# Turning two tensors by VectorE and transfers instead of TensorE, and narrowing some products to strips of 32 columns

## The diff under test

- The convolved image gets its bias in the image's own layout (one VectorE pass over the image before the convolution is added). Its two halves are then turned by VectorE in squares of 32 x 32, and 16 transfers of 256 pieces of 128 bytes place the squares into the token layout. VectorE waits for them in group 46.
- The mixed tokens are turned the same way by VectorE, and 16 transfers of 128-byte pieces place the squares straight into the output.
- The four transposing jobs of an image (tokens, image) go from TensorE; the last expert job moves from group 0 of the next step to group 63, key jobs to groups 40 and 42.
- The products of experts, expert biases and the MLP's hidden layer are each made as four products of 32 columns, the shape that the sums have.

```diff
-    jobs = [(0, "tail", "expert", 7, 1)]
-    jobs += [(1 + n, "finish", "combine", 1, n) for n in range(2)]
+    jobs = [(1 + n, "finish", "combine", 1, n) for n in range(2)]
     jobs += [(4 + n, "conv", "conv", 0, n) for n in range(8)]
-    jobs += [(3, "tail", "image", 1, 0)]
     jobs += [(12, "finish", "features", 0, 0)]
     jobs += [(13 + 8 * i + j, "finish", "hidden", i, j) for i in range(2) for j in range(CHUNKS)]
     jobs += [(17 + 8 * i + n, "finish", "project", i, n) for i in range(2) for n in range(4)]
     jobs += [(29 + n, "conv", "conv", 1, n) for n in range(7)]
     jobs += [(36 + i, "finish", "turn_tokens", i, 0) for i in range(2)]
     jobs += [(38, "finish", "route", 0, 0)]
-    jobs += [(39 + i, "conv", "tokens", i, 0) for i in range(2)]
-    jobs += [(41 + i, "keys", "key", i, 0) for i in range(2)]
+    jobs += [(40 + 2 * i, "keys", "key", i, 0) for i in range(2)]
     jobs += [(45, "finish", "turn_gates", 0, 0)]
     jobs += [(46 + 3 * i, "finish", "expert_bias", i, 0) for i in range(2)]
     jobs += [(at, "finish", "expert", n // 2, n % 2)
-             for n, at in enumerate((43, 44, 47, 48, 52, 53, 54, 55, 56, 57, 58, 59, 61, 62, 63))]
+             for n, at in enumerate((43, 44, 47, 48, 52, 53, 54, 55, 56, 57, 58, 59, 60, 61, 62, 63))]
     jobs += [(50 + n, "attend", "combine", 0, n) for n in range(2)]
-    jobs += [(60, "finish", "image", 0, 0)]
     return sorted(jobs, key=lambda job: job[0])
...
-        bias_conv = sb("bias_conv", [128, C])
+        bias_conv = sb("bias_conv", [C, 1])
...
+        layer0_turned = scratch[:, 0, :].rearrange("p (b a c) -> p b a c", a=4, c=32)
...
-        image_out = sb("image_out", [C, TOKENS])
+        image_out = sb("image_out", [128, BLOCKS, 4, 32])
...
+            def store_image(at):
+                sp.wait_ge(image_squares, 2 * at + 2)
+                by_square = out[at, :, :].rearrange("(b c) (k a t) -> a c b k t", c=32, a=4, t=32)
+                for a in range(4):
+                    for b in range(4):
+                        sp.dma_start(by_square[a, :, b, :, :],
+                                     image_out[32 * a:32 * (a + 1), :, b, :]).then_inc(image_stored[a], 16)
+            def move_tokens(at, kept):
+                sp.wait_ge(layer0_squares, 2 * at + 2)
+                wait(sp, x2_ready, 2 * (at - UNROLL) + 2)
+                for a in range(4):
+                    for b in range(4):
+                        sp.dma_start(tokens[kept][32 * a:32 * (a + 1), :, 32 * b:32 * (b + 1)],
+                                     layer0_turned[32 * b:32 * (b + 1), :, a, :]).then_inc(tokens_moved[a], 16)
...
             def step_program(step, phase, stages):
                 jobs, base, where = job_counter(step, stages)
-                if "tail" in stages:
-                    sp.wait_ge(job_taken, base + where["image", 1, 0] + 1)
-                    sp.dma_start(out[step + OFFSET["tail"], :, :], image_out[:]).then_inc(image_stored, 16)
+                kept = (phase + OFFSET["conv"]) % UNROLL
                 if "attend" in stages:
 
-                    if "tail" not in stages:
-                        wait(sp, scores_ready, step * PAIRS)
+                    wait(sp, scores_ready, step * PAIRS)
                     sp.wait_ge(spill_done[1], 16 * MOVES * step + 16 * MOVES)
                     move_keys(1)
+                if "tail" in stages:
+                    store_image(step + OFFSET["tail"])
                 if "conv" in stages and ("pre" in stages or "attend" not in stages):
 
                     sp.wait_ge(job_taken, base + where["conv", 1, 6] + 1)
                     sp.dma_start(image[:], x[step + OFFSET["pre"], :, :]).then_inc(image_loaded, 16)
+                if "conv" in stages:
+                    move_tokens(step + OFFSET["conv"], kept)
...
+            def in_strips(to, rows, weights, data, start, stop):
+                for first in range(0, rows, STRIP):
+                    last = nc.tensor.matmul(to[first:first + STRIP, :], weights[:, first:first + STRIP], data,
+                                            start=start, stop=stop)
+                return last
...
-                elif kind in ("tokens", "turn_tokens", "image"):
-                    if kind == "turn_tokens":
-                        pe.wait_ge(normed3_ready, 2 * at + i + 1)
-                    elif kind == "tokens":
-                        taken("conv", i, len(CONV_PARTS[i]) - 2)
-                    else:
-                        pe.wait_ge(mixed_ready, BLOCKS * at + 4 * i + 4)
-                    source = {"turn_tokens": normed3, "image": mixed}
+                elif kind == "turn_tokens":
+                    pe.wait_ge(normed3_ready, 2 * at + i + 1)
                     for n in range(4):
-                        blk = 4 * i + n
-                        piece = layer0[:, 128 * blk:128 * (blk + 1)] if kind == "tokens" else source[kind][:, blk, :]
-                        last = nc.tensor.transpose(to[:, 128 * n:128 * (n + 1)], piece, ident[:])
+                        last = nc.tensor.transpose(to[:, 128 * n:128 * (n + 1)], normed3[:, 4 * i + n, :], ident[:])
...
-                    last = nc.tensor.matmul(to[:, :], w_hidden[:, 128 * j:128 * (j + 1)],
-                                            feature_t[:, i * HALF:(i + 1) * HALF], start=True, stop=True)
+                    last = in_strips(to, 128, w_hidden[:, 128 * j:128 * (j + 1)],
+                                     feature_t[:, i * HALF:(i + 1) * HALF], True, True)
...
-                    last = nc.tensor.matmul(to[:, :], gates_t[:, i, :], bias_expert[:], start=True, stop=True)
+                    last = in_strips(to, 128, gates_t[:, i, :], bias_expert[:], True, True)
                 elif kind == "expert":
                     if i % 4 == 0 and j == 0:
                         pe.wait_ge(normed3_split, 2 * at + (i // 4 + 1))
                     for of_data, of_weight in PAIR_PRODUCTS:
-                        last = nc.tensor.matmul(to[:, :], normed3_halves[:, of_data, 128 * i:128 * (i + 1)],
-                                                w_expert[:, of_weight, j * HALF:(j + 1) * HALF],
-                                                start=(of_data + of_weight == 0), stop=(of_data == 1))
+                        last = in_strips(to, 128, normed3_halves[:, of_data, 128 * i:128 * (i + 1)],
+                                         w_expert[:, of_weight, j * HALF:(j + 1) * HALF],
+                                         of_data + of_weight == 0, of_data == 1)
...
-                if "tail" in stages:
-                    mix(base, where, 7)
...
+                    mix(base, where, 7)
...
+            def bias_image():
+                link(nc.vector.tensor_scalar(image[:], image[:], bias_conv[:], None, ALU.add))
+            def turn_layer0(half):
+                nc.vector.transpose(scratch[:, 0, columns_of(half)], layer0[:, columns_of(half)]) \
+                    .then_inc(layer0_squares, 1)
+            def turn_image(at, half):
+                if half == 0:
+                    for a in range(4):
+                        wait(dve, image_stored[a], 16 * MOVES * at)
+                dve.wait_ge(mixed_ready, BLOCKS * at + 4 * half + 4)
+                nc.vector.transpose(image_out[:, blocks_of(half), :, :].rearrange("p k b t -> p (k b t)"),
+                                    mixed[:, blocks_of(half), :].rearrange("p k c -> p (k c)")).then_inc(image_squares, 1)
...
-                elif kind == "tokens":
-                    taken(nc.vector.tensor_tensor(tokens[kept][:, blocks, :], by_token, everywhere(bias_conv), ALU.add))
...
-                elif kind == "image":
-                    taken(nc.vector.tensor_copy(image_out[:, columns], frm[:, :]))
...
+                    if "tail" in stages and group == 4:
+                        turn_image(step + OFFSET["tail"], 1)
                     if "finish" in stages:
                         if group == 0:
                             divide_sums(finish, 3)
                             turn_context(1)
+                        if group == 60:
+                            turn_image(finish, 0)
...
-                        for part, at in enumerate((13, 14, 15, 16, 17, 17, 18, 19, 20, 20, 23, 24)):
+                        for part, at in enumerate((13, 14, 16, 17, 17, 18, 18, 19, 20, 20, 23, 24)):
...
+                        if group == 10:
+                            bias_image()
+                        if group == 27:
+                            made("conv", 0, len(CONV_PARTS[0]) - 2)
+                            turn_layer0(0)
+                        if group == 37:
+                            made("conv", 1, len(CONV_PARTS[1]) - 2)
+                            turn_layer0(1)
                         for part, at in enumerate((46, 47, 50, 51)):
                             if group == at:
                                 if part == 0:
-                                    made("tokens", 1, 0)
```

(17 more changed lines are left out.)

## The program it belongs to

```python
x = x + _L0_conv_ref(_gn(x), L0_conv_weight, L0_conv_bias)        # 3x3 convolution
t = _to_tokens(x)                                                 # (B, C, 1024) -> (B, 1024, C)
t = t + _L1_attn_ref(_ln_t(t), ...)   # 16 heads of 8, softmax(q q^T / sqrt 8) q, combine, MLP 8 -> 512 -> 128
t = t + _L1_ffn_ref(_ln_t(t), router_w, router_b, expert_w, expert_b)   # 8 experts, the best 2 of a token
x = _from_tokens(t, x)                                            # (B, 1024, C) -> (B, C, 32, 32)
```

## Where the time went without the edit

| | before |
|---|---|
| time, median of 3 runs (us) | 4323.22 (4320.15 to 4323.36) |
| the profiled execution's own time (us) | 4323.36 |
| its span (us) | 4321.5 |
| TensorE (PE) busy (us, share) | 4108.3 (95%) |
| ScalarE (ACT) busy | 3891.4 (90%) |
| VectorE (DVE) busy | 3269.3 (76%) |
| GpSimd (POOL) busy | 1770.1 (41%) |
| chain that ended last, by engine | PE 80%, ACT 11%, DVE 8%, POOL 1%, issue 1% |
| transfers of the main queue (q1) | 79568 packets, 169.24 MB, 12.0% of the time of 16 engines (105 ns a packet of 2.1 KB) |

### Profiler output for the unedited kernel

How to read it: one execution, slowest core, us unless ns; L and a number is a source line. 1 busy time by engine, 2 the same in 40 slices (tenths; PEclk the granted TensorE clock), 3 DMA queues, 4 the chain that set the end, 5 groups by cost and what they waited for, 6 DMA issues and landing times.

```text
span 4321.5 us, 81548 instructions
## 1 busy us (share of the span) xinstructions
PE 4108.3 (95%) x32580; PEld 1308.5 (30%) x32580; DVE 3269.3 (76%) x7789; ACT 3891.4 (90%) x4129; POOL 1770.1 (41%) x2058
## 2 busy tenths in 40 slices
PE   3899999999999999999999999999999999999985
PEld 1233323333323333323333323333323333332222
DVE  7467778787778787777787777787777787777745
ACT  0999999999999999999999999999999999999990
POOL 1125444334444334444334444334444334444324
PEclk7999999999999999999999999999999999999996
DMA  2100111111111111111110111110111110111100
GB/s 69 41 26 35 50 50 37 48 33 36 47 50 40 45 35 36 45 50 42 43 39 31 45 50 44 41 44 27 45 50 46 39 46 24 45 50 44 31 16 10
DMA packets 82235, 175.36 MB, mean 41 GB/s; under 512 B 6288, under 2 KB 7640, under 8 KB 81856
## 3 DMA queue, kind: packets, MB, share of 16 engines
q1 hardware_dynamic: 79568, 169.24, 12.0%
q10 hardware_dynamic: 2288, 0.92, 0.1%
HBM read 86.18 MB, written 83.89 MB: 39 GB/s over the span
## 4 chain that ended last, share of the span: by engine, by line
PE 80%; ACT 11%; DVE 8%; POOL 1%; issue 1%; DMA 0%; SPq 0%; DVEq 0%; POOLq 0%
PE sums_acc L475 37%; PE scores L455 13%; ACT probs L635 11%; PE bank L502 9%; PE bank L566 8%; PE bank L550 6%; PE bank L516 2%; PE bank L528 2%; DVE hidden L1070 1%; DVE sums L1011 1%; DVE normed_of L866 1%; DVE scratch L900 1%; PE bank L522 1%; DVE scratch L896 1%; DVE scratch L898 1%
## 5 line engine op out<-in xcount | busy, mean ns | idle before, releaser
L635 ACT ACTIVATE probs<-scores 128x1024 f32<-128x1024 f32 x4096 | 3889.7, 1036 | 317.7 <-PE scores L455 259.2
L475 PE MATMUL sums_acc<-probs,values 128*32 128x512 f32 x16384 | 2097.8, 602 | 35.1 <-DVE sums L1011 34.8
L455 PE MATMUL scores<-queries,keys 32*128 32x512 f16 x8192 | 808.6, 385 | 56.5 <-ACT probs L635 41.1
L687 POOL TENSOR_TENSOR hidden<-hidden 128x512 f32<-128x512 f32 x256 | 340.9, 1332 | 935.2 <-DVE x L1082 705.3
L475 PEld LDWEIGHTS sums_acc<-probs,values 128*32 128x32 f32 x16384 | 365.9, 108 | 659.1 <-issue 584.5
L1085 DVE TENSOR_TENSOR hidden<-bank,gates_unscaled 128x512 f32<-128x512 f32 x499 | 342.6, 687 | 275.9 <-PE bank L566 251.7
L660 POOL TENSOR_TENSOR variance<-token_stats,eps 128x4 f32<-128x4 f32 x256 | 90.0, 351 | 1072.9 <-DVE token_stats L858 1072.9
L455 PEld LDWEIGHTS scores<-queries,keys 32*128 32x128 f16 x8192 | 206.0, 91 | 926.9 <-ACT probs L635 593.8
L502 PE MATMUL bank<-padded,w_conv 128*128 128x512 f16 x1674 | 416.0, 388 | 17.5 <-DVE padded L849 17.5
L566 PE MATMUL bank<-w_expert,normed 128*128 128x512 f16 x1497 | 410.2, 383 | 2.8 <-DVE hidden L1085 2.8
L662 POOL TENSOR_TENSOR rstd<-variance,minus_half 128x4 f32<-128x4 f32 x256 | 262.3, 1025 | 20.1
(11 more groups left out here) (209 smaller groups left out, 3964.5 us busy)
## 6 DMA issues: line engine op xcount, KB each, us to landing
key_rows<-turned SPq DMA_DIRECT2D x128, 256.0 KB
query_rows<-turned SPq DMA_DIRECT2D x128, 256.0 KB
keys<-key_rows SPq DMA_DIRECT2D x128, 256.0 KB
queries<-query_rows SPq DMA_DIRECT2D x128, 256.0 KB
image<-in_x SPq DMA_DIRECT2D x32, 512.0 KB, 3.3
out_image<-image_out SPq DMA_DIRECT2D x32, 512.0 KB, 3.0
sums<-in_conv_w SPq DMA_DIRECT2D x1, 576.0 KB, 5.4
probs<-in_expert_w SPq DMA_DIRECT2D x1, 512.0 KB, 7.7
```

The lines of the kernel that those rows point to most:

```text
L455: last = nc.tensor.matmul(scores[pair % 3][:, head % 2 * HALF:(head % 2 + 1) * HALF], keys[rows, quad, 128 * blk:128 * (blk + 1)], queries ...
L475: last = nc.tensor.matmul(sums_acc[STRIP * head:STRIP * (head + 1), :], values[:, blk, 8 * (quad // 2) + 2 * head + quad % 2, :], probs[:, ...
L635: nc.scalar.activation(probs[:, at % RING, :], scores[at % 3][:, :], ACT.Exp, scale=SCORE_SCALE).then_inc(probs_ready, 1)
L687: link(nc.gpsimd.tensor_tensor(pair[:, 0, :], pair[:, 0, :], pair[:, 1, :], ALU.add))
```

## Measured

The edit saved 1.7% of the run time.

The kernel after took 4248.65 us (median of 4 runs, 4247.25 to 4250.56) beside 4323.11 us of the kernel before: 74.5 us less, a ratio of 0.983 with a 95% interval of 0.9813 to 0.9847. The forecast of 4200 us was on the right side and its range held the time, but the gain is 60% of the one forecast. It is 1.7%: where 2% divides a faster kernel from one that is the same, this is the same, to which the forecast gave a chance of 0.04.

The account below looks back on a forecast made before the run. TensorE sets the pace, with ScalarE a floor 6% below. Of 6.5 us a step off TensorE, 4.5 was counted, times 31 steps, 140 us, less 20 at start and end: 4200 us, range 4130 to 4295.

Parts of the forecast that it names:

- The transposes: TensorE, steady step: taking an image's sixteen f32 transposes of tokens and image off it saves 2.6 us a step.
- ScalarE as a floor: Steady step: ScalarE alone needs 120.5 us, TensorE would fall to 121.6; so only 4.5 of 6.5 us counted.
- The strips: TensorE, experts, biases and hidden products: keeping the sums' shape saves 0.15 us a job, 26 jobs, 3.9 us a step.
- VectorE's order: No term for it; VectorE's swapped work was put at about one microsecond more, inside its idle fifth.
- The start and the end: Start and end of the kernel: transfers replace quick transposes on a bare chain, 20 us lost.
- The feared side: Token transfers: 105 ns per 128-byte piece stops VectorE 9 us each step, ending near 4440 us; slower had chance 0.12.

## Review

### Why the prediction came out as it did

The main cause: the whole gain of 74.5 us comes from two parts of the change, the products in strips of 32 columns and the new places of a few VectorE passes, and the turning of the two tensors by VectorE and transfers, after which the change is named, costs time. The kernel before with the strips alone took 50.8 us less, with the moved passes alone 30.1 less, and with both but without any turning 88.3 less: that kernel runs at 4234.2 us, 14 us under the whole change. Without strips it looks the same, with intervals that overlap: the moved passes take 30.1 us off alone, and 22.9 together with the turning. (The turning here includes the moves of some jobs that go with it; no run separates them.)

The forecast was 4.5 us a step (a step of the main loop, 64 groups of scores, exponentials and sums, is one image's worth of work) less 20 us at the ends; a step became 3.3 us shorter, and the ends cost 22.7. That the time fell in the range is in part luck: the moved passes, which the forecast put at nothing, take 30.1 us off alone, while the transposes, which were to bring most of 2.6 us a step, brought 0.5.

- **The transposes.** The prediction counted sixteen f32 transposes, 2.6 us a step, as work off TensorE that would mostly become time. This step failed. They are off TensorE, but beside strips and moved passes the step is only 0.5 us shorter for it (125.8 us with the turning, 126.3 without). In the freed groups ScalarE is the next in line: with nothing behind the sums TensorE waited 0.44 us for ScalarE in such a group. Its waits for ScalarE came to 72.5 us in 3700 where there were none before, 46.2 of them also without the turning, so that 26.3 come with it.

- **ScalarE as a floor.** The prediction named it and took two of 6.5 us a step off for it. It takes somewhat more. With a quarter of the exponentials left out in both kernels the distance between before and after is 146 us, twice that with whole ones, and 6.0 us a step instead of 3.3. Most of the 6.0 can be counted from rows: 26 jobs (experts, expert biases, hidden layer) at 0.10 us in strips (2.6), four groups that last 1.32 us instead of the 1.91 of a group with transposes (2.4), and waits for VectorE's saving of the sums that fell from 40.0 to 10.3 us in 3700, 1.39 to 0.34 a step (1.05). Against them stand 0.5 us a step of other waits (15.1 in 3700), so that about as much stays uncounted. The work off TensorE was nearly that of the forecast, in another composition, and ScalarE's pace kept 2.7 us of it a step. (The forecast's step of 128 us left out the one activation for the gates; with 129 of them a step took 129.2 us.)

- **The strips.** Forecast at 0.15 us a job, they measured 0.10: a period of 1.97 us instead of 2.07. The 0.15 compared sums behind sums (0.85 us) with a job behind sums (1.00), but a job in strips still begins 0.88 us after the sums, and it takes 0.77 us to the next scores instead of 0.75. The direction was right: a job with the shape of the work before it begins sooner, and alone this is worth 50.8 us. The Trainium skill, TensorEngine Tiling (Array Packing), section Key Properties, says that a change of the tiling mode drains TensorE. The trace agrees, with 1.00 us against 0.88 from the sums to the job.

- **VectorE's order.** The prediction passed over this term. VectorE passes of 1.2 to 1.6 us stood just ahead of the saving of the sums (VectorE's transposing copy out of the accumulator) in two places of a step, and TensorE, which needs that saving before it may start the next sums, waited 33.3 us in 3700 for it; the page of before shows it beside TensorE's largest row (34.8 us of idle time released by the saving). The change moves these passes away in three lines of its VectorE schedule. Moved alone, with nothing else, they bring 30.1 us and TensorE has no wait left between 250 and 3950 us.

- **The start and the end.** Forecast at 20 us lost, they measured 22.7: 8.1 to the first exponential, 10.4 in a stop during the first image, 4.2 behind the last exponential. The place was right. The cost at the start is not the bytes but 16 issues one after another, 0.66 us each, 10.5 us for an image's tokens; with half of the issues given to another engine at the start, the stop of 11.8 us shrank to 1.45 and the kernel took 4240.8 us. The last output has 16 such issues as well, 10.35 us of them, and without the turning 97.7 us follow the last exponential instead of 104.0; whether the issues are the cause there was not tested alone.

- **The feared side.** The strongest way to a slower kernel, 105 ns for each piece of 128 bytes, did not come. (The 4440 us named for it do not follow from its own terms: 31 steps of 9 us on 4200 make 4479.) The main queue's share rose from 12.0% to 16.2% for 273,920 more packets, which makes 9.9 ns a packet (0.162 x 16 x 4246.9 less 0.12 x 16 x 4321.5 us, over the packets). The old output transfers, 16.8 of the 169.24 MB before, are gone from that difference; if their time went by bytes, 823 us, a small packet took 12.9 ns. So it is 10 to 13 ns, by this estimate, and VectorE has no wait for these transfers between 250 and 3950 us. A large packet's time was no guide to a small one's. The Trainium skill, DMA: Bandwidth & Descriptors, section "Why small descriptors are slow (HBM only)", says that transfers from SBUF to SBUF are not slowed much by small descriptors. Here a piece of 128 bytes moved at half to two thirds of the bytes per time of a 2.1 KB packet; half of the pieces go to HBM, and no run here separates the two.

### What to carry to other kernels

Before work is taken off the engine that leads, look at what the engine behind it does in those very groups: beside the other two parts 2.6 us of transposes a step were worth 0.5 us, and the transfers that replaced them cost 26 us at the ends. A wait that ends in one small row, here the saving of an accumulator by an engine that runs its program in order, can be worth more than the work around it, and moving the passes ahead of it cost nothing that shows here. When a change has several parts, run each alone: the one that it is named after need not be the one that pays.

### What the runs showed of the hardware

Three numbers were not expected. Issuing a transfer of 256 pieces of 128 bytes occupied SyncE's queue for 0.61 us in the median (0.66 from one issue to the next), so that sixteen of them are a serial 10.5 us, and the last landed 1.9 us behind its issue. A piece of 128 bytes took an estimated 10 to 13 ns of a data engine where a packet of 2.1 KB took 105. And four products of 32 columns took almost the same time as one of 128 (an expert's twelve 0.83 us, its three whole ones 0.82), while they began 0.12 us sooner behind other products of 32 columns.
